# Final transposes and stores spread over the last FFN stage, and two reorderings of TensorE's work in the local attention

### What does this kernel compute?

```python
# outer part, per sequence: pre-norm attention, 16 heads of 64, over 2048 tokens
x1 = x + attn(layernorm(x))
# inner part on layernorm(x1), two layers; its two rows of 8192 tokens are the 8 cores' sequences as given to it
def _layer(x, ...):
    h = shift_token(x)                      # second half of the features one token later
    q, k, v = split(h @ wqkv)               # 8 heads of 64
    q, k = rotary(l2norm(q) * qs), rotary(l2norm(k) * ksc)
    o = local_attention(q, k, v)            # windows of 512, this one and the one before
    x = x + o @ wo
    h = layernorm(shift_token(x))
    a, g = split(h @ w1 + b1)               # 2 x 2730 columns
    return x + (a * gelu(g)) @ w2 + b2
y = layer(layer(layernorm(x1)))
out = x1 + y
```

### Which lines change?

Three things. The result's tiles 0 to 7 (the first half of the tokens, done in half 0 of the last FFN) are transposed, added to x1 and stored between w1 units of half 1, one tile after each of the units 4, 9, ..., 39, through the banks `CX` and `FL`; tiles 8 to 15 follow at the end through four banks instead of two. x1 goes into eight buffers that lie over `xb`, and is loaded from the time on when the last sums over `xb` are taken. In the value stage the q and k steps stand one step closer to the values: eight steps with two value tiles or one, ten in all instead of eleven. In the attention the rotation of a pair's last step goes behind the context product of its unit (M % 18 == 16).

```diff
-            for i in range(11):
-                if i >= 3:
-                    pe_qi_norm(e, l, 0, i - 3)
-                if i < 8:
-                    pe_vi(e, l, 2 * i)
-                if 1 <= i <= 8:
-                    pe_qi_proj(e, l, 0, i - 1, 0, 8)
-                if i < 8:
-                    pe_vi(e, l, 2 * i + 1)
-                if 2 <= i <= 9:
-                    pe_qi_rot(e, l, 0, i - 2)
+        VI_STEPS = [(2 * i, 2 * i + 1) for i in range(6)] + [(12 + i,) for i in range(4)]
+            for i, tiles in enumerate(VI_STEPS):
+                if i >= 2:
+                    pe_qi_norm(e, l, 0, i - 2)
+                pe_vi(e, l, tiles[0])
                 if i < 8:
+                    pe_qi_proj(e, l, 0, i, 0, 8)
+                for t in tiles[1:]:
+                    pe_vi(e, l, t)
                 if 1 <= i <= 8:
+                    pe_qi_rot(e, l, 0, i - 1)
...
         # pe_iscore: the first two units wait for two value tiles each
-                e.wait_ge(*vi_evA.at(l, NT - 2))
-                e.wait_ge(*vi_evB.at(l, NT - 1))
+                e.wait_ge(*vi_evA.at(l, 12 + 2 * M))
+                e.wait_ge(*vi_evB.at(l, 13 + 2 * M))
...
         # pe_iattn
+                        if i == 8 and not odd:
+                            pe_ictx(e, l, M - 3)
                         if not odd and i >= 1:
                             pe_qi_rot(e, l, p + 1, i - 1)
...
-                if M >= 3:
+                if M >= 3 and not (M < 54 and M % 18 == 16):
                     pe_ictx(e, l, M - 3)
...
+        FIN_UNITS = tuple(range(4, 44, 5))
+        xr = [xb.rearrange("p c n -> p (c n)").bitcast(F32)[:, t * 1024:(t + 1) * 1024] for t in range(8)]
...
         def pe_ffn_in(e, l, ms):
             for n in range(0 if ms else 4, 2 * NU):
                 pe_ffn_unit(e, l, ms, n)
+                if l and ms and n in FIN_UNITS:
+                    pe_final_tile(e, FIN_UNITS.index(n))
...
         # pe_ffn_out: w2's first groups in CX and FL
+                elif l and ms:
+                    e.wait_ge(*f_o.at(6 + gq, 1))
...
+        def sp_xr(e, t):
+            if t >= 8:
+                e.wait_ge(*o_st[t % 8].at("out", t - 8))
+            e.dma_start(xr[t % 8], x1s_d[t * 128:(t + 1) * 128, :]).then_inc(*xr_ld[t % 8].up("x1", t, by=16))
+
         def sp_final(e):
-            e.wait_ge(*f_a.at(1, 1, NU - 1, 1))
-            for t in range(NT + 2):
-                if t < NT:
-                    if t >= 4:
-                        e.wait_ge(*o_st[t % 4].at(t - 4))
-                    e.dma_start(xr[t % 4], x1s_d[t * 128:(t + 1) * 128, :]).then_inc(*xr_ld[t % 4].up(t, by=16))
-                if t >= 2:
-                    e.wait_ge(*f_o.at(t - 2, 1))
-                    e.dma_start(out_d[(t - 2) * 128:(t - 1) * 128, :],
-                                xr[(t - 2) % 4]).then_inc(*o_st[(t - 2) % 4].up(t - 2, by=16))
+            e.wait_ge(*ln_sx.at(1, 3))
+            for t in range(8):
+                sp_xr(e, t)
+            for t in range(NT):
+                e.wait_ge(*f_o.at(t, 1))
+                e.dma_start(out_d[t * 128:(t + 1) * 128, :],
+                            xr[t % 8]).then_inc(*o_st[t % 8].up("out", t, by=16))
+                if t < 8:
+                    sp_xr(e, t + 8)
...
+        def fin_bank(t):
+            return (CX, FL)[t % 2] if t < 8 else (SC[0], SC[1], CX, FL)[t % 4]
+
+        def pe_final_tile(e, t):
+            if t == 0:
+                e.wait_ge(*w2_add.at(1, 0, 7, 1))
+            elif t == 8:
+                e.wait_ge(*f_h.at(1, 1, NU - 1, 1))
+                e.wait_ge(*w2_add.at(1, 1, 7, 1))
+            if 2 <= t < 8:
+                e.wait_ge(*f_o.at(t - 2, 1))
+            elif t >= 12:
+                e.wait_ge(*f_o.at(t - 4, 1))
+            for c in range(DC):
+                m = e.transpose(fin_bank(t)[:, c * 128:(c + 1) * 128],
+                                xfT[:, c, 1 + t * 128:1 + (t + 1) * 128], idf)
+            m.then_inc(*f_tp.up(t))
+
+        def dve_final_tile(e, t):
+            e.wait_ge(*xr_ld[t % 8].at("x1", t))
+            e.wait_ge(*f_tp.at(t))
+            for h in range(2):
+                sl = slice(h * 512, (h + 1) * 512)
+                e.tensor_tensor(xr[t % 8][:, sl], fin_bank(t)[:, sl], xr[t % 8][:, sl],
+                                ALU.add).then_inc(*f_o.up(t, h))
```

More of the change, by code:

```diff
@@ L311, in build_program @@
         att.close()
-        fin = contextlib.ExitStack()
-        xr = [SB(f"xr{i}", [128, 1024], F32, fin) for i in range(4)]
-        fin.close()
         hn = SB("hn", [128, DC, 1024], BF16, inner)
@@ L1091, in dve_vi_phase @@
             e.wait_ge(*tab_ld.at(l))
-            for i in range(11):
+            for i, tiles in enumerate(VI_STEPS):
+                if tiles[0] % 2 == 0:
+                    dve_vi(e, l, tiles[0])
+                if i >= 2:
+                    dve_qi_out(e, l, 0, i - 2)
                 if i < 8:
-                    dve_vi(e, l, 2 * i)
-                if i >= 3:
-                    dve_qi_out(e, l, 0, i - 3)
+                    dve_qi_raw(e, l, 0, i)
+                    dve_qi_square(e, l, 0, i)
                 if 1 <= i <= 8:
[L1098 to L1101, removed]
+                    dve_qi_sin(e, l, 0, i - 1)
         def act_vi_phase(e, l):
-            for i in range(11):
-                if i >= 3:
-                    act_qi_rnorm(e, l, 0, i - 3)
-                if i < 8:
-                    act_vi(e, l, 2 * i + 1)
+            for i, tiles in enumerate(VI_STEPS):
+                if i >= 2:
+                    act_qi_rnorm(e, l, 0, i - 2)
+                if tiles[-1] % 2:
+                    act_vi(e, l, tiles[-1])
         def pool_vi_phase(e, l):
-            for i in range(10):
-                if i >= 2:
-                    pool_qi_sum(e, l, 0, i - 2)
+            for j in range(8):
+                pool_qi_sum(e, l, 0, j)
             pool_wqi(e, l, 3)
@@ L1626, in dve_ffn_unit @@
                                    gg[n % 2][r, :], ALU.add, ALU.mult).then_inc(*f_h.up(l, ms, u, hf))
+        FIN_UNITS = tuple(range(4, 44, 5))
+        xr = [xb.rearrange("p c n -> p (c n)").bitcast(F32)[:, t * 1024:(t + 1) * 1024] for t in range(8)]
+        xr_ld, o_st = x_ld, xo_ld + x1_st
+        f_tp = sem("out_transposed"); f_o = sem("out_added")
         def pe_ffn_in(e, l, ms):
@@ L1647, in dve_ffn_in @@
                 dve_ffn_unit(e, l, ms, n)
+                if l and ms and n in FIN_UNITS:
+                    dve_final_tile(e, FIN_UNITS.index(n))
                 if ms == 0 and n in (25, 33):
@@ L1740, in pool_ffn_out @@
                     pool_wqi(e, 1, h)
-        xr_ld = ring("x1_reloaded", 4); f_tp = sem("out_transposed"); f_o = sem("out_added")
-        o_st = ring("out_stored", 4)
+        def sp_xr(e, t):
+            if t >= 8:
+                e.wait_ge(*o_st[t % 8].at("out", t - 8))
+            e.dma_start(xr[t % 8], x1s_d[t * 128:(t + 1) * 128, :]).then_inc(*xr_ld[t % 8].up("x1", t, by=16))
         def sp_final(e):
-            e.wait_ge(*f_a.at(1, 1, NU - 1, 1))
-            for t in range(NT + 2):
-                if t < NT:
-                    if t >= 4:
-                        e.wait_ge(*o_st[t % 4].at(t - 4))
-                    e.dma_start(xr[t % 4], x1s_d[t * 128:(t + 1) * 128, :]).then_inc(*xr_ld[t % 4].up(t, by=16))
-                if t >= 2:
-                    e.wait_ge(*f_o.at(t - 2, 1))
-                    e.dma_start(out_d[(t - 2) * 128:(t - 1) * 128, :],
-                                xr[(t - 2) % 4]).then_inc(*o_st[(t - 2) % 4].up(t - 2, by=16))
-            for t in range(NT - 4, NT):
-                e.wait_ge(*o_st[t % 4].at(t))
@@ L1760, in pe_final @@
-        def pe_final(e):
[L1761 to L1770, removed]
@@ L1772, in dve_final @@
-        def dve_final(e):
[L1773 to L1779, removed]
+            e.wait_ge(*ln_sx.at(1, 3))
+            for t in range(8):
+                sp_xr(e, t)
@@ new lines, in sp_final @@
+            for t in range(NT):
[4 more added lines that the diff above has]
+                    sp_xr(e, t + 8)
+            for t in range(8, NT):
+                e.wait_ge(*o_st[t % 8].at("out", t))
+        def fin_bank(t):
[14 more added lines that the diff above has]
+            m.then_inc(*f_tp.up(t))
@@ new lines, in dve_final_tile @@
+        def dve_final_tile(e, t):
[5 more added lines that the diff above has]
+                                ALU.add).then_inc(*f_o.up(t, h))
+        def pe_final(e):
+            for t in range(8, NT):
+                pe_final_tile(e, t)
+        def dve_final(e):
+            for t in range(8, NT):
+                dve_final_tile(e, t)
```

### What did one profiled run look like?

The page is one execution under the profiler, slowest core; times in us unless marked ns, Lnnn a source line. Parts: engine busy times, 40 slices in busy tenths (PEclk is TensorE's granted clock), DMA queues, the critical chain, the costliest instruction groups (busy, mean ns, idle before and its releaser), DMA issues.

```text
span 2337.5 us, 33297 instructions; the slowest of 8 cores (2317.8 to 2337.5 us)
## 1 busy us (share of the span) xinstructions
PE 2135.8 (91%) x10384; PEld 853.7 (37%) x10384; DVE 1057.3 (45%) x1624; ACT 1158.6 (50%) x1409; POOL 644.1 (28%) x892
## 2 busy tenths in 40 slices
PE   4999999999988888888999999997887999999994
PEld 1422222222224432223444444442322444444443
DVE  3756666666645446757222222125766422222213
ACT  3479999999995426766222211004776332121100
POOL 1332222222213514550313411213552121321000
PEclk8999999999998788989999999999998999999996
DMA  8231110100035501020464455520002263455437
GB/s 216 37 55 24 23 24 15 27 15 14 15 91 120 169 1 19 6 42 14 74 97 68 78 83 75 100 45 10 10 11 49 41 103 62 75 86 79 79 56 261
DMA packets 64486, 144.22 MB, mean 62 GB/s; under 512 B 7488, under 2 KB 12096, under 8 KB 64320
## 3 DMA queue, kind: packets, MB, share of 16 engines
q0 software_dynamic: 45376, 84.95, 24.0%
q1 hardware_dynamic: 18944, 57.14, 8.1%
HBM read 201.83 MB, written 16.78 MB: 94 GB/s over the span
## 4 chain that ended last, share of the span: by engine, by line
PE 76%; DMA 9%; DVE 6%; issue 4%; ACT 3%; POOL 1%; DVEq 0%; SPq 0%; ACTq 0%; POOLq 0%
PE SC L1598 24%; PE CX L693 8%; PE CX L1689 6%; PE FL L579 6%; PE FL L1689 6%; PE SC L679 6%; PE FL L1008 5%; DMA x1s<-xt 2%; PE SC L972 2%; ACT E L732 2%; PE SC L516 2%; PE FL L1240 2%; PE CX L1187 2%; DMA wqk<-wq_t 2%; DMA out<-xr 1%
## 5 line engine op out<-in xcount | busy, mean ns | idle before, releaser
L1598 PE MATMUL SC<-hn,w 128*128 128x512 bf16 x2752 | 597.2, 379 | 5.7 <-DVE h L1625 3.6
L732 ACT ACTIVATE E<-SC,negB 128x1024 bf16<-128x1024 f32 x512 | 543.2, 1121 | 36.3 <-PE SC L679 31.5
L1598 PEld LDWEIGHTS SC<-hn,w 128*128 128x128 bf16 x2752 | 268.8, 98 | 332.2 <-issue 9.5
L1625 DVE SCALAR_TENSOR_TENSOR h<-SC,params,gg 128x512 bf16<-128x512 f32 (+1 forms) x176 | 132.0, 750 | 454.3 <-ACT gg L1609 445.0
L1609 ACT ACTIVATE gg<-SC,params 128x512 bf16<-128x512 f32 x168 | 115.3, 686 | 427.1 <-PE SC L1598 427.1
L693 PE MATMUL CX<-E,va 128*128 128x512 bf16 x1024 | 302.7, 380 | 1.8 <-DVE CB L757 0.9
L679 PE MATMUL SC<-qT,kT 64*128 64x512 bf16 x1024 | 200.4, 387 | 5.7 <-ACT E L732 1.6
L579 PE MATMUL FL<-hT,wqk 128*128 128x512 bf16 x512 | 181.2, 392 | 14.6 <-DMA wqk<-wq_t 14.6
L615 POOL TENSOR_TENSOR sq<-qraw 128x512 bf16<-128x512 bf16 x64 | 66.4, 1038 | 343.2 <-DVE qraw L590 343.2
L1689 PE MATMUL CX<-h,w 128*128 128x512 bf16 x704 | 154.7, 379 | 0.7 <-DMA w<-w_t 0.7
L1689 PE MATMUL FL<-h,w 128*128 128x512 bf16 x704 | 154.6, 379 | 0.0
(11 more groups left out here) (153 smaller groups left out, 2601.0 us busy)
## 6 DMA issues: line engine op xcount, KB each, us to landing
w<-w_t POOLq DMA_DIRECT2D x64, 352.0 KB, 5.6
w<-w1a_t POOLq DMA_DIRECT2D x84, 256.0 KB, 4.9
w<-w1g_t POOLq DMA_DIRECT2D x84, 256.0 KB, 4.0
ctxT<-x SPq DMA_DIRECT2D x16, 512.0 KB, 14.3
xt<-x SPq DMA_DIRECT2D x16, 512.0 KB, 4.4
x1s<-xt SPq DMA_DIRECT2D x16, 512.0 KB, 5.3
xr<-x1s SPq DMA_DIRECT2D x16, 512.0 KB, 5.8
out<-xr SPq DMA_DIRECT2D x16, 512.0 KB, 6.7
```

What stands on the lines that cost most here:

```text
L732: e.activation(E[n % 4], SC[n % 2], AF.Exp, bias=negB[:, g % 2:g % 2 + 1], scale=0.125).then_inc(*ex.up(g, n))
L1598: m = e.matmul(ps, w1[w1_slot(ms, k)][:, c * 128:(c + 1) * 128], hn[:, c, hf * 512:(hf + 1) * 512], start=c == 0, stop=c == 7)
L1625: e.scalar_tensor_tensor(h2[r, u, hf * 512:(hf + 1) * 512], SC[0][r, b], b1a_sb[r, l, u:u + 1], gg[n % 2][r, :], ALU.add, ALU.mult).then_i ...
```

### What were the times without the change?

| | us |
|---|---|
| median of 3 runs | 2335.32 (2334.06 to 2336.39) |
| the profiled execution's own time | 2339.2 |
| span of its slowest core (core 2) | 2337.5 (cores 2317.8 to 2337.5) |
| TensorE busy, share of the span | 2135.8 (91%) |
| VectorE, ScalarE, GpSimd busy | 1057.3, 1158.6, 644.1 |
| final transposes (L1768), first start to last | 2281.3 to 2329.2 |
| norm sums (L1049) in 810 to 890 us, TensorE idle before them for VectorE | 12.5 in 8 waits, the longest 2.9 |

### What was predicted before the run?

The prediction took DMA to bound the kernel's end. From 2335.3 us it took 29 (shorter tail net of moved transposes), 3 (context product) and 1 (value stage), and added 1 (loads): about 2304 us, between 2295 and 2315.

### What happened to the run time?

Run time went down by 1.2%.

The changed kernel takes 0.9878 of the time before, 95% interval 0.9862 to 0.9894; from 2335.3 us that is about 2307 us, a gain of 28.5 us. The profiled execution has spans from 2284.2 to 2303.6 us over the cores, and core 7 is the slowest.

A forecast was written before the change was run, and what follows sets the result against it.

The forecast's parts named there:

- DMA bounds the end, TensorE is idle in it: After the last w2 product: transfers of 5.7 to 7 us set the chain until 2337.5; TensorE busy only 25.6 us.
- A tail of 18.5 us: Kernel end with eight tiles left and x1 already there: about 18.5 us in place of 56.2, -37.7 us.
- Each moved tile costs its transposes, 1.08 us, +8.6 in all: w1 units of the last half: TensorE has no slack, so eight moved tiles add 1.08 us each, +8.6 us.
- The reloads beside the weight stream cost 1 us, and may hold up w1 tiles by 4 us each: Last half's weight stream: added loads cost +1 us; on the other side, each x1 reload delays a w1 tile, +32.
- the forecast of 2345 us: Strongest other side, no chance given: x1 reloads hold up w1 tiles (+32), tail keeps 30 us; total about 2345 us.
- The context product fits into the rotation's wait, -3 us: Attention, last rotation of a head pair: the 0.56 us context product fits into its wait, six times, -3 us.
- The value stage gets 1 us shorter: Value stage: loses a step, norm sums still wait for VectorE, the 2.9 us wait comes twice; -1 us.

### Why the total was right and two of its terms were wrong

**The main cause.** The kernel got 28.5 us faster because its end, from the last w2 product on, fell from 56.5 to 16.4 us (medians of the cores), against 6.9 us that the eight moved tiles cost in the w1 stretch. With this part of the change alone the kernel took 2305.15 us, ratio 0.985: nothing of the gain is in the other two parts. The end went down in three steps. With x1 loaded ahead for half the tiles, twice the buffers and banks, and all sixteen tiles still there it was 43.5 us; with half the tiles moved out, but x1 for the other half loaded late, 27.4; with that loaded ahead too, 16.4. What is taken away is bytes: 15.2 MB in 57 us became 4.2 MB.

**"DMA bounds the end, TensorE is idle in it" was right.** With eight buffers in place of four and all tiles at the end, each transfer only queued longer, 8 to 12 us, and the end still took 43.5 us. The traffic is the larger part of it; buffers and banks have a part too, as the rate while transfers ran rose from 290 to 334 GB/s.

**"A tail of 18.5 us" was too long; it measured 15.0, counted from the first transpose as the prediction does** (16.4 from the last w2 product). The term that was mis-sized is the stores' rate. The prediction gave eight stores 14 us at 300 GB/s, near the 267 that the old end moved; they ran at 397 GB/s (2292.5 to 2302.5 us on core 7), which makes about 10.6 us for 4.2 MB. In the new end VectorE's adds (1.3 us a tile, 9.65 of 15 us) keep step with stores of 1.3 us each. That reloads are in the old end and not in the new one is not shown to be the reason for the rate: in the run with the last eight x1 tiles loaded late, one core moved 328 GB/s with stores alone. The last section has what the rate does go with.

**"Each moved tile costs its transposes, 1.08 us, +8.6 in all" had the mechanism right and the size a quarter too large.** The stretch grew by 6.9 us, 0.86 us for each tile. The 1.08 us is eight transposes from the first start to the last end, behind an idle engine; between other matmuls the end of the last one overlaps the next unit. The Trainium skill (TensorE: Matmul & The Clock Gate, Part 4: PE-mode transpose) gives about 275 ns for one 128x128 transpose in bf16 within a kernel; here, in f32 and between w1 units, the median is 272 ns, so the trace is close to it in length. What the stage pays is the distance from one to the next, 0.86 / 8 = 0.11 us, 0.4 of it.

**"The reloads beside the weight stream cost 1 us, and may hold up w1 tiles by 4 us each" did not come about.** The first is a term of the sum, the second the condition of the forecast of 2345 us. TensorE was busy for 231.37 of 231.50 us in that stretch, at 111 GB/s of traffic.

**"The context product fits into the rotation's wait, -3 us" was wrong.** It did fit, and nothing came of it. With only this part changed, the ratio was 1.0004 (0.9976 to 1.0032), and from the context product of unit 12 to that of unit 14 both kernels take 5.78 us. The failed step is the stop at the first wait. VectorE's chain (two evictions, raw copy, product with the cosines, then the product with the sines behind the rotation) sets when the norm sum can run, and the context product had been the filler between rotation and norm sum. Pulled forward, it left the wait before the norm sum longer by the same 0.55 us (1.00 for 0.45). TensorE's idle time in an attention is 25.8 us with and without this part; its busy time grew by 2.2 us, at a mean granted clock of 0.92 for 0.93.

**"The value stage gets 1 us shorter" was wrong, by +6 us in layer 1.** (The stage computes the value tiles, and between them the first head pair's q and k.) The count of norm-sum waits was right (13.2 for 12.8 us on one core). What it left out is when the projection's weights arrive: in layer 1 their load is issued behind layer 0's last w2 product, and the first projection had already waited 0.9 us behind three value tiles. Behind one tile it waited 4.3 us, and its eight matmuls then took 3.48 for 1.89 us, at a granted clock of 0.53. With three value tiles put back ahead of it, the stage fell from 68.8 to 64.4 us. The wait of 0.9 us stood in the trace before: a wait on a transfer that is nearly nothing means that there is no slack to move its reader forward.

It also left out that the stage and the attention behind it share a stretch of low clock. The last norm sum waits 2 to 3 us for VectorE. With the old order the attention's first scores came right behind it, and the granted clock over the attention's first 20 us was 0.90; with the new order a value tile comes between, and it is 0.98. So the value stage got longer by something that the attention gained: with this part alone the attention was 169.5 for 171.6 us (means), all of it busy time (143.8 for 145.8), and value stage and attention together grew by 0.5 us in layer 0 and 3.7 in layer 1.

**How the sum still fit.** The end and the moved tiles together gave -33.2 us where the prediction had -28 for it, with its +1 for the reloads. The two value stages took +5.4 where it had -1, and the two attentions +0.6 where it had -3. That makes -27.2 against -32, with 28.5 measured. The total was right to 3 us because a gain that was too small by 5 us stood against two terms that were wrong by 10 together. By parts, only the end and the moved tiles were forecast; that the sum came this near is luck.

**Open.** Why the moved rotation, with equal idle time, comes with a lower mean clock (0.92 for 0.93) was not settled. It costs 1.2 to 2.2 us an attention by the traces, too little for the interval of that run's total.

### What carries over to other kernels?

Ask of an end in which DMA is the bound what of its traffic can happen before: results that are done early can leave early, through banks that are idle then, and inputs of the last step can be there. The price is TensorE time in a stretch without slack, read from the distance between instructions and not from the length of one.

When an order of work changes, judge a stage together with the one behind it: here a value stage got longer partly by slow running that the attention behind it had paid for before.

Before a unit of work is put into a wait, follow the engine that causes the wait one step further: if the next reader waits for the same engine, the hole only moves. And before a reader of a transfer is moved forward, look at when the transfer is issued, not only whether its wait is small now.

### What did the runs show of the hardware that was not expected?

The rate of 512 KB transfers differed by a third between stretches in which the DMA engines were equally busy, and it did not go with their direction. With the last eight x1 tiles loaded late, core 1 moved 366 GB/s while its reloads ran and 328 with stores alone, both at a DMA share of 1.00 or 1.01; core 0, some 13 us behind it, moved 292 while its reloads ran (share 0.97) and 421 with stores alone (1.03). With all sixteen tiles at the end, core 1 moved 418 GB/s at 2276 to 2284 us, with reloads and stores mixed, and 332 at 2288 to 2300; core 0 moved 311 at 2284 to 2300 and 415 at 2304 to 2314. Counted from each core's own start, each of the two is slow where the other moves data too and fast where it does not. In the new end their stores hardly meet (about 2279 to 2290 us on core 0, 2288 to 2299 on core 1) and run at about 400; in the old end all cores moved data for about 50 us, at about 290. The traces do not align the cores' clocks in time, and no run changed only this, so that the neighbour is the cause is likely and not shown.

The Trainium skill (HBM Reference, Specifications (TRN2)) says that a core that streams alone gets about 425 GB/s and about 358 when both cores of a pair do. The stretches at 415 to 421 agree with the first figure; those at 292 to 332 lie below the second.

The moved transposes, eight at a time between w1 units, did not bring the clock down: the granted clock is 1.00 over the 231.5 us on core 7.
